# Expert weights kept in SBUF and read through a TensorE register; the up products as three products of fp16 halves

**Trace summary.** One profiled execution on the slowest core, in us unless ns is written; L12 is line 12 of the kernel. 1 busy time (PEld: TensorE's weight loads), 2 busy tenths in 40 slices (PEclk: granted clock), 3 DMA queues, 4 the chain that ended last, 5 costly groups with the idle time before them and its releaser, 6 DMA issues.

```text
span 536.6 us, 15647 instructions
## 1 busy us (share of the span) xinstructions
PE 479.6 (89%) x4764; PEld 388.0 (72%) x4764; DVE 443.2 (83%) x1768; ACT 344.3 (64%) x793; POOL 308.2 (57%) x447
## 2 busy tenths in 40 slices
PE   3989999999999999989999899999999999999700
PEld 2866666767666666666666699999899999999700
DVE  5976877997777697978787679889998888889896
ACT  5566567776856767667667465764556566666562
POOL 2541121557785486576886768777776555544420
PEclk9999999999999999999999999999999999999955
DMA  5257744347164433633410576878999899999599
GB/s 157 68 163 225 195 119 122 90 100 196 42 182 135 105 96 84 148 110 110 134 39 30 178 272 219 278 248 249 290 333 295 276 300 312 299 302 321 175 326 252
DMA packets 75076, 101.59 MB, mean 189 GB/s; under 512 B 10750, under 2 KB 58785, under 8 KB 74994
## 3 DMA queue, kind: packets, MB, share of 16 engines
q1 hardware_dynamic: 54114, 77.61, 48.9%
q0 software_dynamic: 6416, 12.93, 6.8%
q10 hardware_dynamic: 14464, 10.06, 6.2%
HBM read 74.40 MB, written 32.38 MB: 199 GB/s over the span
## 4 chain that ended last, share of the span: by engine, by line
PE 37%; issue 19%; DVE 17%; POOL 17%; ACT 4%; DMA 3%; SPq 1%; ACTq 1%; POOLq 0%; DVEq 0%
PE sbk L953 10%; POOL sorted_d L1653 8%; PE avb L965 5%; PE mbk L965 5%; POOL rs L1639 2%; POOL kept L1630 2%; PE mbk L828 2%; PE sbk L795 2%; PE avb L768 2%; PE avb L870 1%; DVE pexs L1425 1%; PE sbk L855 1%; DVE pexs L1455 1%; DVE stat L1461 1%; PE mbk L943 1%
## 5 line engine op out<-in xcount | busy, mean ns | idle before, releaser
L1653 POOL DMA_INDIRECT sorted_d<-pay,slot x96 | 97.0, 1010 | 35.8 <-issue 24.8
L1156 DVE TENSOR_REDUCE mx<-mbk 128x4 f32<-128x768 f32 x96 | 91.1, 949 | 25.7 <-PE mbk L828 25.3
L1667 POOL DMA_INDIRECT expert_d<-pexs,dest x70 | 70.0, 1000 | 42.6 <-DVE pexs L1455 24.8
L633 ACT ACTIVATE pexs<-sbk 128x768 f32<-128x768 f32 x96 | 77.5, 807 | 21.9 <-PE sbk L855 20.5
L675 ACT ACTIVATE pexs<-sbk,stk 128x256 f32<-128x256 f32 (+1 forms) x152 | 59.6, 456 | 14.1 <-PE sbk L953 13.1
L953 PE MATMUL sbk<-pexs,stk 128*128 128x256 f32 (+1 forms) x304 | 67.0, 363 | 0.4 <-issue 0.2
L953 PEld LDWEIGHTS sbk<-pexs,stk 128*128 128x128 f32 x304 | 52.0, 190 | 5.8 <-issue 0.8
L1667 POOL DMA_INDIRECT expert_d<-xT,dest x33 | 33.1, 1002 | 21.8 <-DVE xT L1455 10.2
L1616 POOL TENSOR_TENSOR kept<-h,lnb 128x384 f32<-128x384 f32 x16 | 16.0, 1002 | 45.3 <-DVE h L1131 45.2
L855 PE MATMUL sbk<-stk 49*64 49x192 f16 (+1 forms) x512 | 33.0, 250 | 4.5 <-ACT kq L609 2.3
L768 PE MATMUL avb<-ident 128*128 128x128 f32 x246 | 36.2, 287 | 0.0
(11 more groups left out here) (255 smaller groups left out, 1171.3 us busy)
## 6 DMA issues: line engine op xcount, KB each, us to landing
stk<-pack_d SPq DMA_DIRECT2D x38, 706.5 KB
pexs<-pack_d SPq DMA_DIRECT2D x18, 706.5 KB
stack_d<-kq ACTq DMA_DIRECT2D x48, 192.0 KB, 2.4
stk<-stack_d SPq DMA_DIRECT2D x64, 144.0 KB
xn<-sorted_d SPq DMA_DIRECT2D x47, 132.0 KB
pack_d<-in_w SPq DMA_DIRECT2D x16, 256.0 KB
xin<-in_xp SPq DMA_DIRECT2D x16, 128.0 KB, 4.1
h<-in_txt SPq DMA_DIRECT2D x16, 128.0 KB, 3.1
```

The costliest lines, as they stand in the source:

```text
L633: act.activation(pex[p % 2][m][:, :, :], sbk[:, :, 0:COLS], ACT.Exp, scale=0.25).then_inc(a_pex, 1)
L1156: dve.tensor_reduce(dst, mbk[:, :, 0:COLS].rearrange("p h (c s) -> p h c s", c=2), AX.X, ALU.max).then_inc(d_mx, 1)
L1653: pool.indirect_dma_start(sorted_d[:, :], bass.IndirectOffsetOnAxis(ap=slot[p % 6][:, 2 * k + w:2 * k + w + 1], axis=0), pay[p % 6][:, k, ...
L1667: pool.indirect_dma_start(expert_d[:, :], bass.IndirectOffsetOnAxis(ap=dest[fin % DESTS][:, k:k + 1], axis=0), ye[fin % RESULTS][:, k, :], ...
```

**Old kernel.**

| | us |
|---|---|
| median of 3 executions | 542.31 (539.5 to 544.6) |
| the profiled execution's own time | 538.33 |
| its span in the trace, from first to last instruction | 536.6 |
| TensorE matmuls busy (PE) | 479.6 (89%) |
| TensorE weight loads busy (PEld) | 388.0 (72%) |
| VectorE busy (DVE) | 443.2 (83%) |
| ScalarE busy (ACT) | 344.3 (64%) |
| GpSimd busy (POOL) | 308.2 (57%) |
| mean granted TensorE clock, share of full | 0.975 |

**Task.**

```python
xf = x.reshape(-1, D)                       # 6144 x 128
logits = xf @ router_w                      # 8 experts
gate_vals, idx = jax.lax.top_k(logits, K)   # K = 2
gates = jax.nn.softmax(gate_vals, axis=-1)
out = jnp.zeros_like(xf)
for e in range(E):
    h = jax.nn.relu(xf @ w1[e] + b1[e]) @ w2[e] + b2[e]   # 128 -> 512 -> 128
    y = _layernorm(xf + h, gamma[e], beta[e])
    w = jnp.sum(jnp.where(idx == e, gates, 0.0), axis=-1)
    out = out + w[:, None] * y
```

**Change tried.**

- w1 and w2 of all eight experts are loaded once into SBUF. w1 is multiplied by 256 on GpSimd, rounded to fp16 on ScalarE (the high half), and the rest is kept as fp16 by a subtraction on GpSimd (the low half). w2 stays fp32 and goes where the stacked keys and queries were.
- The packed row holds only b1, gamma, beta and b2 (389 floats a partition, was 1413).
- Once a tile, TensorE loads the expert's number from the plan into a register (the load takes no bounds, so none is checked), and 12 up and 8 down matmuls take their weight rows at an address from that register.
- The turned tokens are split too: ScalarE writes the high half (times 256), TensorE subtracts it in PSUM by a matmul with a diagonal of -1/256, ScalarE writes the low half.
- Each up product is high x high + low tokens x high weights + high tokens x low weights: three fp16 matmuls where one fp32 matmul was. ReLU's scale takes out the factor 65536.
- Some small buffers share memory, some semaphores are joined, and the order of the steps is changed.

Its core:

```diff
-AT_B1 = F + FC * D
+AT_B1 = 0
 AT_ID = AT_B1 + FC
 AT_LN = AT_ID + 1
-WROW = F + FC * D + FC + 1 + 3 * D
+WROW = FC + 1 + 3 * D
+SPLIT = 256.0
 
...
-        ws = [stk32[:, i * (4 * COLS):i * (4 * COLS) + WROW] for i in range(4)] + [flat0[:, i * WROW:(i + 1) * WROW] for i in range(2)]
+        ws = [flat0[:, i * WROW:(i + 1) * WROW] for i in range(6)]
+        w1s = sb("w1s", [P, NE, 2, F], F16)
+        w1f = flat1[:, 0:NE * F].rearrange("p (e f) -> p e f", e=NE)
+        w2s = stk32[:, 0:NE * FC * D].rearrange("p (e c d) -> p e c d", e=NE, c=FC)
...
-        xsT = [room(2048 + 256 * i, (G,)) for i in range(2)]
+        xsT = [room(2048 + 256 * i, (G,)).bitcast(F16).rearrange("p (a t) -> p a t", a=2) for i in range(2)]
...
             def pack(e):
 
-                sp.wait_ge(small_made, 1)
-                for at, src in ((0, a["w1"][e]), (AT_B1, small[:, e, :]), (AT_LN, a["gamma"][e:e + 1, :].to_broadcast([P, D])),
+                sp.wait_ge(setup, 3)
+                for at, src in ((AT_B1, small[:, e, :]), (AT_LN, a["gamma"][e:e + 1, :].to_broadcast([P, D])),
                                 (AT_LN + D, a["beta"][e:e + 1, :].to_broadcast([P, D])),
                                 (AT_LN + 2 * D, a["b2"][e:e + 1, :].to_broadcast([P, D]))):
                     sp.dma_start(pack_d[e, :, at:at + src.shape[1]], src).then_inc(pack_out, 16)
-                sp.dma_start(pack_d[e, :, F:F + FC * D].rearrange("p (c d) -> p c d", c=FC),
-                             a["w2"][e].rearrange("(c p) d -> p c d", p=P)).then_inc(pack_out, 16)
-            PACKS = 6 * NE
+            PACKS = 4 * NE
+
+            def first_weights():
+
+                sp.dma_start(w1f, a["w1"].rearrange("e p f -> p e f")).then_inc(w12_in, 16)
+
+            def second_weights(i):
+
+                after(sp, pe_s, PAIRS - 4 + i, MERGED)
+                lo, hi = 3 * i, min(3 * i + 3, NE)
+                sp.dma_start(w2s[:, lo:hi, :, :].rearrange("p e c d -> p (e c) d"),
+                             a["w2"][lo:hi].rearrange("e (c p) d -> p (e c) d", p=P)).then_inc(w12_in, 16)
...
             def load_weights(g):
                 e = sp.value_load(plan[0:1, 1, slot_of(g):slot_of(g) + 1])
-                if g < 4:
-
-                    after(sp, pe_s, PAIRS - 4 + g, MERGED)
-                elif g < 6:
+                if g < 6:
 
                     after(sp, pe_av, PAIRS - 2, 2)
                 after(sp, b_y, g - 6)
-                after(sp, b_dn, g - 6)
                 sp.dma_start(ws[g % 6], pack_d[bass.ds(e, 1), :, :].rearrange("a p f -> (a p) f")).then_inc(ws_in[g % 6], 16)
 
-            load_weights(0)
-            load_weights(1)
+            second_weights(0)
+            second_weights(1)
             for p in range(EARLY_PAIRS - 6, EARLY_PAIRS):
                 after_dma(sp, sent, p, 6)
             load(0)
             load(1)
+            second_weights(2)
+            load_weights(0)
+            load_weights(1)
...
+            def high_weights(e):
+                act.wait_ge(w1_made, e + 1)
+                act.activation(w1s[:, e, 0, :], w1f[:, e, :], ACT.Copy).then_inc(act_fills, 1)
...
+                if p == 1 and m == 0:
+                    act.wait_ge(w1_made, 2 * NE)
...
-            def step_b(nxt, cur):
-                if 0 <= nxt < GRID:
-                    act.wait_ge(b_xt, nxt + 1)
-                    after(act, b_up, nxt - 2, 2)
-                    n = chunks(nxt) * P
-                    act.activation(xsT[nxt % 2][:, 0:n], (bank[6] if nxt else gen_of("b0", 0))[:, 0:n], ACT.Copy).then_inc(b_xs, 1)
-                if 0 <= cur < GRID:
-                    n = chunks(cur) * P
+            def turned(t):
+                return (bank[6] if t else gen_of("b0", 0))[:, 0:chunks(t) * P]
+
+            def high(t):
+
+                if t < GRID:
+                    act.wait_ge(b_xt, t + 1)
+                    after(act, b_up, t - 2, 2)
+                    act.activation(xsT[t % 2][:, 0, 0:chunks(t) * P], turned(t), ACT.Copy, scale=SPLIT).then_inc(b_hi, 1)
+
+            def low(t):
+
+                if t < GRID:
+                    act.wait_ge(b_ng, t + 1)
+                    act.activation(xsT[t % 2][:, 1, 0:chunks(t) * P], turned(t), ACT.Copy, scale=SPLIT).then_inc(b_xs, 1)
+
+            def hidden(t):
+
+                if t < GRID:
+                    n = chunks(t) * P
                     for c in range(FC):
-                        act.wait_ge(b_up, cur * 2 + c // 2 + 1)
+                        act.wait_ge(b_up, t * 2 + c // 2 + 1)
                         if c == 0:
-                            after(act, b_dn, cur - 2)
-                        act.activation(hid[cur % 2][:, c, 0:n], bank[4 + c // 2][:, (c % 2) * G:(c % 2) * G + n],
-                                       ACT.Relu, bias=ws[cur % 6][:, AT_B1 + c:AT_B1 + c + 1]).then_inc(b_hid, 1)
-                if ROOT <= cur - 2 < GRID:
-                    old = cur - 2
-                    after(act, b_rs, old - 2)
-                    act.wait_ge(b_mv, old + 1)
-                    act.activation(sd4[old % 2][:, 0:chunks(old)], mv4[old % 2][:, 0:chunks(old), 1], ACT.Sqrt, bias=epsf[:, 0:1]).then_inc(b_sd, 1)
+                            after(act, b_dn, t - 2)
+                            after_dma(act, ws_in, t)
+                        act.activation(hid[t % 2][:, c, 0:n], bank[4 + c // 2][:, (c % 2) * G:(c % 2) * G + n], ACT.Relu,
+                                       bias=ws[t % 6][:, AT_B1 + c:AT_B1 + c + 1], scale=1.0 / (SPLIT * SPLIT)).then_inc(b_hid, 1)
+
+            def root(t):
+
+                if ROOT <= t < GRID:
+                    after(act, b_rs, t - 2)
+                    act.wait_ge(b_mv, t + 1)
+                    act.activation(sd4[t % 2][:, 0:chunks(t)], mv4[t % 2][:, 0:chunks(t), 1], ACT.Sqrt, bias=epsf[:, 0:1]).then_inc(b_sd, 1)
+
+            def step_b(t):
+                low(t + 1)
+                hidden(t)
+                high(t + 2)
+                root(t - 2)
...
-                step_b(t + 1, t)
-            weighted(0); step_b(-1, GRID); weighted(1); step_b(-1, GRID + 1)
+                step_b(t)
...
-            def step_b(nxt, cur, old):
-                if 0 <= nxt < GRID:
-                    after_dma(pe, xs_in, nxt)
-                    if nxt == 0:
+            expert = {}
+
+            def which(t):
+
+                if t < GRID:
+                    pe.wait_ge(plan_made, 1 if t < EARLY else 3)
+                    expert[t] = pe.value_load(plan[0:1, 1, slot_of(t):slot_of(t) + 1])
+
+            def turned(t):
+                return bank[6] if t else gen_of("b0", 0)
+
+            def turn(t):
+
+                if t < GRID:
+                    after_dma(pe, xs_in, t)
+                    if t == 0:
                         freed(gen_at, "b0", 0)
-                    if nxt == 1:
+                    if t == 1:
                         after(pe, d_cn, PAIRS - 1)
-                    after(pe, b_xs, nxt - 1)
-                    turned = bank[6] if nxt else gen_of("b0", 0)
-                    for k in range(chunks(nxt)):
-                        last = pe.transpose(turned[:, k * P:(k + 1) * P], xs[nxt % 6][:, k, 0:D], ident[:, :])
+                    after(pe, b_xs, t - 1)
+                    for k in range(chunks(t)):
+                        last = pe.matmul(turned(t)[:, k * P:(k + 1) * P], xs[t % 6][:, k, 0:D], ident[:, :], start=(k == 0), stop=True,
+                                         is_transpose=True, skip_group_check=True)
                     last.then_inc(b_xt, 1)
-                if 0 <= cur < GRID:
-                    after_dma(pe, ws_in, cur)
-                    pe.wait_ge(b_xs, cur + 1)
-                    if cur == 0:
-                        after(pe, a_pex, PAIRS - 1, MERGED)
-                    n = chunks(cur) * P
+
+            def drop_high(t):
+
+                if t < GRID:
+                    n = chunks(t) * P
+                    pe.wait_ge(b_hi, t + 1)
+                    pe.matmul(turned(t)[:, 0:n], less[:, :], xsT[t % 2][:, 0, 0:n], start=False, stop=True,
+                              skip_group_check=True).then_inc(b_ng, 1)
+
+            def up(t):
+
+                if t < GRID:
+                    n = chunks(t) * P
                     for c in range(FC):
-                        after(pe, b_hid, cur - 1, FC, c + 2 - c % 2)
-                        last = pe.matmul(bank[4 + c // 2][:, (c % 2) * G:(c % 2) * G + n],
-                                         ws[cur % 6][:, c * P:(c + 1) * P], xsT[cur % 2][:, 0:n], start=True, stop=True)
+                        if c == 0:
+                            pe.wait_ge(b_xs, t + 1)
+                        after(pe, b_hid, t - 1, FC, c + 2 - c % 2)
+                        if t == 0 and c == 0:
+                            pe.wait_ge(w1_made, 2 * NE)
+                            after(pe, a_pex, PAIRS - 1, MERGED)
+                        for i, (x, w) in enumerate(((0, 0), (1, 0), (0, 1))):
```

(127 more changed lines are left out.)

13 lines of the change are left out of this document (6 added, 7 removed).

**Estimate beforehand.** TensorE was taken to set the pace in the experts' stage. From 542.3 us, minus 14 for shorter up products, plus 1 (VectorE), 1 (attention stage) and 5 (TensorE's queue), gave about 535 us, with 8 chances in 10 for 524 to 552.

**Outcome.** The kernel now needs 9.7% more time.

The changed kernel takes 593.01 us (median of 10 executions, 591.61 to 597.74) against 541.26 us (median of 10) for the kernel before: the ratio is 1.097, with a 95% interval of 1.093 to 1.101. It is slower by about 52 us. The profiled execution has a span of 590.4 us where the one before had 536.6, so 53.8 us more are to be found in the two traces.

A forecast was written before the change was run, and what follows sets the result against it.

The forecast's parts named there:

- its last term: In TensorE's queue, the register load and the addresses made from it cost 5 us over 56 tiles, a guess.
- its rival: In TensorE's queue, the register load stands still, 0.5 us exposed per tile: 28 us lost, 556 us; slower had chance 0.22.
- The slower case: Register load in TensorE's queue waits as long as SyncE's, 0.81 us; 0.5 us exposed per tile gives 556 us; slower 0.22.
- The size of the up product: Experts' stage, full tile: 13 fp16 matmuls at 112 ns take 1.46 us in place of 1.73.
- What the shorter step is worth: Experts' stage: 0.27 us gained for each of 47 full tiles, half for 9 half tiles, together about 14 us.
- 1 us for VectorE: Experts' stage: VectorE, busy 47.11 of 50 us in one window, takes back 1 us of the gain.
- The attention stage: Attention stage: 16 GpSimd and 8 ScalarE passes over weights lose 1 us.
- DMA: Experts' stage: DMA, busy 0.93, delays nothing, so taking w1 and w2 out of the packed row saves no time by itself.

**Why the prediction was wrong.**

The prediction was 535 us, faster by about 1%; the kernel took 593 us, 41 us above its range. It named the right place (TensorE's queue of instructions) in its last term and in its rival, and put far too small a number there.

**The main cause: TensorE's queue of instructions became longer than its matrix work.** This is the step that failed: the prediction allowed "5 us over 56 tiles as a guess" for the register load and the addresses made from it. With w1 and w2 at fixed addresses (every tile then uses expert 0's) and the load gone, the kernel takes 547.2 us against 593.0 us, so this term is 45.8 us.
**The slower case had a wrong mechanism.** It said that the register load would leave 0.5 us exposed in each tile, 556 us in all. With the load kept, its value unused and all addresses fixed the kernel took 547.0 us, the same as without the load (547.2 us): the load's 0.36 us in the queue cost nothing there. Its price was taken from SyncE's queue, where a gap of 0.81 us held a load and more; in TensorE's queue the next instruction starts 0.36 us after the load.

**The size of the up product was right.** 13 fp16 matmuls at an estimated 112 ns gave 1.46 us and a step of 3.46 us; the kernel with fixed addresses shows 109 ns, and a step of 3.43 us. In the changed kernel's time this gain isn't seen, as its steps are held by the queue.

**What the shorter step is worth was put too high.** The prediction had 14 us, less 1 us for VectorE. With fixed addresses and no load, it takes 167.4 us from the up product of tile 5 to that of tile 55, against 172.5 us before: 5.1 us. One loss is in tiles 13 to 19, which took 27.1 us before and take 29.0 there, with steps of up to 4.85 us. VectorE, which also works out the plan of the later tiles in this stretch, is busy 28.47 of 30 us and TensorE only 26.25:

```profile
371.00:401.00 30.00, 26.25 (x229) 23.54 (x228) 28.47 (x136) 16.11 (x49) 21.61 (x21) 1.00 0.51 139
```

How VectorE's lateness reaches TensorE can be read in the timeline. ScalarE waits for the variance of an earlier tile (line 1549) and takes its square root (line 720); the new low half (line 701) stands behind that in ScalarE's list, and TensorE's next transposes (line 999) wait for the low half:

```profile
376.95 0.25 DVE L1549 BATCH_NORM_AGGREGATE mv<-stat 128x2 f32<-128x6 f32 x2
377.30 0.29 ACT L720 ACTIVATE sd<-mv,epsf 128x2 f32<-128x2 f32 x1 [2.00 <-DVE mv L1549]
377.50 0.36 ACT L701 ACTIVATE pexs<-mbk 128x256 f16<-128x256 f32 x1
378.01 0.41 PE L999 MATMUL mbk<-ident,xn 128*128 128x128 f32 x2 [0.69 <-ACT pexs L701]
```

From 371 to 401 us TensorE waited so four times, 2.4 us in all, and once 1.2 us for the plan; in the kernel before it waited 0.4 us over the same tiles, for a DMA. So the 1 us put down to VectorE was too little, and it came by the split's chain; no run changed the order of that list. The other loss is at the nine tiles of 128: the steps with their up products go from 2.90 only to 2.87 us, and the steps right behind, with a full up product and half a down product, from 2.73 to 2.75 us, where TensorE waits 0.17 us for the new high half.

**The attention stage cost more than 1 us.** The same weighted sum of the last pair (first line before, second after) starts 2.6 us later:

```profile
303.12 0.53 PE L870 MATMUL avb<-pexs,vxs 128*32 128x192 f32 x8
305.69 0.53 PE L915 MATMUL avb<-pexs,vxs 128*32 128x192 f32 x8
```

These 2.6 us arise early: a reduction to maxima by VectorE in the attention stage already starts at 65.68 us instead of 63.25. GpSimd's 16 passes over the weights fall just there (its busy tenths in the third and fourth of 40 slices went from 4 and 1 to 6 and 9). That they are the cause was read from the traces and not tested.

**The start of the experts' stage wasn't in the sum.** From tile 0 to tile 5 the changed kernel takes 31.0 us against 21.0, and with fixed addresses it still takes 28.9. With the later first tile (5.4 us there) this is 13.3 us, which eats the 5.1 us and leaves the kernel without any queue cost 8.1 us slower than the kernel before in the traces, and 6.8 us by the medians. The granted clock is a part of it: before, it was full from 20 to 500 us, and here it was 0.50 (the 1.2 GHz level) from 323.6 to 330.4 us, after TensorE had been busy only 6.52 of 10.2 us. In that stretch the steps of tiles 1 and 2 took 3.74 and 5.47 us; in the trace of the kernel that keeps the load and fixes the addresses, where the clock was full from 323.8 to 331.0 us, they took 3.15 and 3.75. That puts about 2.3 of the 13.3 us down to the clock. The new high and low halves put ScalarE's and TensorE's lists into a longer chain while the last attention pairs still run on the same lists, which is read from the lists and not tested. With the bounds at the load, putting the up product of tile 1 ahead of the one-hot count of attention pair 13 moved a wait from one step to the next and gained nothing (560.3 us against 558.5), so that placement isn't the whole of it, and the cause in detail stays open.

**DMA.** The prediction gave the smaller packed row no gain. DMA's share fell from 0.93 to 0.45 between 400 and 450 us, and the kernel got slower; with fixed addresses the full step got 0.3 us shorter, about what the shorter up product gives. No run made the row smaller by itself.

**What to carry to other kernels.**

Before short matmuls get their addresses from a register, count the instructions ahead of each one and set their spacing, not their recorded duration, against the matmul's time. With fewer columns the matmul gets shorter and these instructions don't. Give bounds where a register is loaded, so that its many uses need no check, and look in the trace of the queue whether any are left. Where a chain gets one more exchange between two engines, look at what stands ahead of it in each engine's list: here a square root that waited for VectorE held up the new low half, and with it TensorE.

**What the runs showed of the hardware.**

- An assert in TensorE's queue is recorded with 18 ns, and a register operation behind it starts 76 to 77 ns after the assert did. A register operation is recorded with 46 ns, and the next one of the same product starts 124 ns after it (median of 560 cases in the kernel with bounds at the load).
- TensorE's queue and its matrix unit overlap: 11.5 us for asserts alone and 11.5 us for address arithmetic alone, but 46 us for both.
- Loading a register from SBUF on TensorE, 302 ns as recorded, cost nothing that could be measured with fixed addresses (546.99 us with it, 547.19 without).
- A busy PE row doesn't tell the two limits apart: it showed 47.29 of 50 us in a stage that the queue held up. The weight loads did: busy 37.42 us of 50, where they had been 47.70.
- With more idle time of TensorE at the stage's start the granted clock fell. From 320 to 350 us it was 0.94 in the changed kernel and 0.77 with bounds at the load, where it had been 1.00, so part of that time ran at the 1.2 GHz level; from 300 to 320 us TensorE had been busy 16.04 us in the changed kernel and 15.84 with the bounds, where it had been 18.13. The idle time alone doesn't tell: with fixed addresses and the load kept TensorE was busy 5.36 of 8.5 us (315.3 to 323.8), and the clock stayed full for the 7 us behind.
